# Choosing the experts inside attention's plan, turned rows kept for the shared experts, and a token table in bf16 batches

## What was changed

- The choice of experts goes from `route` into `attend`: 18 steps for the first seven blocks that finish, placed by the plan after the seventh block's output work, and the same 18 steps for the last block behind its gate logits. They are the operations of lines 1247 to 1296 on 28 and on 4 tiles of tokens. ScalarE makes one exponential for each.
- The plan's order of side work (`BESIDE`) and its rules for room on VectorE are changed; one scratch tile is shared with another.
- The turned rows that the gate logits are computed from are stored to memory (`xn_turned`), and `route` loads them as `XT` in one transfer.
- Nine of the 18 experts' weights are loaded in `attend`, once the first choice is made; the rest is loaded in `route`.
- `route` counts by one matmul and a reduction. The token table is built in 8 batches in bf16: VectorE makes the one-hot parts, ScalarE scales them by row and by tile, and TensorE multiplies.

```diff
-PRE = 3
-BESIDE = [("projection", 3), ("output", 0), ("projection", 4), ("projection", 5), ("output", 1), ("projection", 6),
-          ("output", 2), ("projection", 7), ("output", 3), ("output", 4), ("output", 5), ("output", 6),
-          ("output", 7)]
+PRE, EARLY_EXPERTS = 3, 9
+BESIDE = [("projection", 3), ("projection", 4), ("projection", 5), ("projection", 6), ("output", 0), ("output", 1), ("output", 2), ("projection", 7), ("output", 3), ("output", 4), ("output", 5), ("output", 6), ("output", 7)]
...
+        CHOICES, CHOICE_STEPS = [(0, BLOCKS - 1), (BLOCKS - 1, BLOCKS)], 18
...
-            ROOM, hot = 1.9, set(diagonal)
+            ROOM, hot, near = 1.9, set(diagonal), {t + LAG for t in last} | {t + LAG - 1 for t in last}
...
+                load[t + LAG - 1] += 0.3
...
             def fits(t, cost):
-                return load[t] + cost <= ROOM if cost < 1 else load[t] <= 0.7 and load[t + 1] + cost <= 2 * ROOM
+                if cost < 1:
+                    return load[t] + cost <= ROOM
+                return load[t] <= 0.7 and load[t + 1] + cost <= 2 * ROOM and (cost <= ROOM or t + LAG - 1 not in near)
...
+            def choice(g, t):
+                for n in range(CHOICE_STEPS):
+                    t = work(("choice", g, n), t + 3 if n == 1 else t, 1.3)
+                return t
...
+            sp.wait_ge(p_out, len(late) * OUT_DMAS * 16)
+            sp.wait_ge(g_chosen, 1)
+            sp.dma_start(W[:, 0:EARLY_EXPERTS, :],
+                         w["experts"][0:EARLY_EXPERTS].rearrange("e p n -> p e n")).then_inc(weights_in, 16)
...
+                    if t == at["x2T", j, DC - 1, "take"]:
+                        pool.wait_ge(spare_used, place["x2T", j, DC - 1] + 1)
+                        nc.gpsimd.dma_start(turned[:, :, y_blocks[j]], oT).then_inc(xT_kept, 16)
...
+            def exp_logits(g):
+                act.wait_ge(g_ex_in, g + 1)
+                ex = choosing[g][0]
+                nc.scalar.activation(ex, ex, ACT.Exp).then_inc(g_ex_rdy, 1)
...
+                    qn, rb = p_qn.rearrange(HEAD_COLS, d=HD), p_f.rearrange(HEAD_COLS, d=HD)
...
+                        if j:
+                            dve.wait_ge(xT_kept, 16 * j)
...
+            def choose(g, n):
...
+                if n == 0:
+                    if upto == BLOCKS:
+                        dve.wait_ge(o_xn_kept, 16 * BLOCKS)
+                    then(red(mx, logits[:, tiles, :], AX.X, ALU.max))
+                    tt(ex, logits[:, tiles, :], mx[:, :, None].to_broadcast(all16), ALU.subtract).then_inc(g_ex_in, 1)
+                if n == 1:
+                    dve.wait_ge(g_ex_rdy, g + 1)
+                    then(red(tot, ex, AX.X, ALU.add))
+                    then(nc.vector.reciprocal(tot, tot))
+                    then(tt(orig, ex, tot[:, :, None].to_broadcast(all16), ALU.mult))
...
+                    if part == 4 and m == 1:
+                        then(tt(chosen[:, tiles, :], one0, one1, ALU.add))
+                        dve.sem_inc(g_chosen, 1)
...
+        counts = psum[:, 1, :].rearrange("p (t e) -> p e t", e=EXPERTS)
+        tokens = psum[:, 2, 0:2 * E_TILES]
+        TT, BATCHES, BATCH_BUFS = 4, TILES // 4, 4
+        HITS, ALL = ET + 2 * E_TILES, ET + 3 * E_TILES
+        take = carve(pairs[:])
+        hits = [take([P, TOP, TT, ALL], BF16) for _ in range(BATCH_BUFS)]
+
+        def parts_of(k):
+
+            hit = hits[k % BATCH_BUFS]
+            return hit[:, :, :, 0:ET], hit[:, :, :, HITS:], hit[:, :, :, ET:ET + E_TILES], hit[:, :, :, ET + E_TILES:HITS]
...
+            sp.dma_start(W[:, EARLY_EXPERTS:, :],
+                         w["experts"][EARLY_EXPERTS:].rearrange("e p n -> p e n")).then_inc(weights_in, 16)
...
-            for i in range(XN_BUFS, BLOCKS):
-                sp.wait_ge(x_rdy, (i - XN_BUFS + 1) * DC)
-                sp.dma_start(xn[:, i % XN_BUFS], kept[i]).then_inc(xn_in[i % XN_BUFS], 16)
-            sp.dma_start(W[:], w["experts"].rearrange("e p n -> p e n")).then_inc(weights_in, 16)
+            sp.dma_start(XT[:], xn_turned).then_inc(turned_in, 16)
...
+            act.wait_ge(const_in, 16 * CONSTS)
+            for k in range(BATCHES):
+                own, of_tile, by_row, by_tile = parts_of(k)
+                act.wait_ge(hit_rdy, 2 * k + 1)
+                nc.scalar.activation(by_row, of_tile, ACT.Copy, scale=index[:, 0:1])
+                for t in range(TT):
+                    done = nc.scalar.activation(by_tile[:, :, t, :], of_tile[:, :, t, :], ACT.Copy,
+                                                scale=float(k * TT + t))
+                done.then_inc(pair_rdy, 1)
...
+            then(red(first[:], counts, AX.X, ALU.add))
+            then(nc.vector.tensor_scalar(count[:], first[:], float(ET - 1), None, ALU.add))
+            then(nc.vector.tensor_scalar(count[:], count[:], ET.bit_length() - 1, None, ALU.logical_shift_right))
+            then(nc.vector.tensor_copy(n_tiles[:], count[:]))
...
+            then(tt(pos, one[:], place[:, None, :, :].to_broadcast(both16), ALU.mult))
+            then(red(slotf[:], pos, AX.X, ALU.add))
...
+            for k in range(BATCHES):
+                own, of_tile, by_row, by_tile = parts_of(k)
+                tiles = slice(k * TT, (k + 1) * TT)
                 dve.wait_ge(pair_used, k + 1)
-                row = one_hot[k % PAIR_BUFS]
-                nc.vector.tensor_scalar(row[:, 0:ET], column[:], within[:, n, t:t + 1], None, ALU.is_equal)
-                nc.vector.tensor_scalar(row[:, ET:PAIR], tile_start[:], tile_at[:, n, t:t + 1], index[:, t:t + 1],
-                                        ALU.is_equal, ALU.mult).then_inc(pair_rdy, 1)
+                tt(of_tile, numbers[:, None, None, 0:E_TILES].to_broadcast(places),
+                   tile_at[:, :, tiles, None].to_broadcast(places), ALU.is_equal).then_inc(hit_rdy, 1)
+                tt(own, numbers[:, None, None, :].to_broadcast(rows), within[:, :, tiles, None].to_broadcast(rows),
+                   ALU.is_equal).then_inc(hit_rdy, 1)
...
+            dve.wait_ge(pair_used, BATCHES + BATCH_BUFS)
+            then(nc.vector.tensor_copy(low_part[:], tokens[:, 0:E_TILES]))
+            then(nc.vector.scalar_tensor_tensor(out=token[:], in0=tokens[:, E_TILES:2 * E_TILES], scalar=float(P),
+                                                in1=low_part[:], op0=ALU.mult, op1=ALU.add))
...
+            nc.tensor.matmul(psum[:, 1, :], ones[:], chosen[:].rearrange("p t e -> p (t e)"), start=True,
+                             stop=True).then_inc(count_rdy, 1)
...
-            for k in range(TOP * TILES):
+            for k in range(BATCHES):
                 pe.wait_ge(pair_rdy, k + 1)
-                row = one_hot[k % PAIR_BUFS]
-                nc.tensor.matmul(tokens, row[:, 0:ET], row[:, ET:PAIR], start=(k == 0),
-                                 stop=(k == TOP * TILES - 1)).then_inc(pair_used, 1)
+                pe.wait_ge(hit_rdy, 2 * k + 2)
+                for n in range(TOP):
+                    for t in range(TT):
+                        hit = hits[k % BATCH_BUFS][:, n, t, :]
+                        last = nc.tensor.matmul(tokens, hit[:, 0:ET], hit[:, ET:HITS],
+                                                start=(k == 0 and n == 0 and t == 0),
+                                                stop=(k == BATCHES - 1 and n == TOP - 1 and t == TT - 1))
+                last.then_inc(pair_used, 1)
```

More of the change, by code:

```diff
@@ L424, in project, with attend @@
     return within
-def attend(nc, w, W, X, V, logits, xn_rows, psum, q_parts, k_parts, rows, rows_in, x_in, p_outq, p_outk, lo_rdy, parts_out, consts,
-           const_in, within):
+def attend(nc, w, W, X, V, one, chosen, weight, xn_rows, xn_turned, psum, q_parts, k_parts, rows, rows_in, x_in, p_outq, p_outk, lo_rdy, parts_out, consts,
+           const_in, within, weights_in):
     with ExitStack() as ctx:
@@ L562, in plan @@
                     again = i + Y_BUFS
+                    for g, (_, upto) in enumerate(CHOICES):
+                        if i == upto - 1:
+                            choice(g, ends[kind])
                     assert again >= BLOCKS or at["yT", i, DC - 1, "take"] <= last[begins[y_blocks[again]]] + TURN
@@ L594, in attend @@
         p_f = p_raw[:, :, 0:QK]
[L595 removed]
+        p_ra = arena([P, BT, QK])
         p_sg = p_raw[:, :, QK + KV:COLS]
+        arena = carve(flat[:, ALL_EXPERTS * EW - KEPT:])
         y = arena([P, Y_BUFS, BT, DIM])
@@ L601, in attend, with choice_tiles @@
         wo = arena([P, DC, DIM])
+        logits, outT = arena([P, TILES, EXPERTS]), arena([P, BLK])
         gw = sb("o_gw", [P, DC, EXPERTS])
+        g_bias, g_order = sb("g_bias", [P, EXPERTS]), sb("g_order", [P, EXPERTS])
+        g_before = sb("g_before", [P, GROUPS * GROUPS])
+        PG = EXPERTS // GROUPS
+        def choice_tiles(space, tiles):
+            take = carve(space)
+            return ([take([P, tiles, EXPERTS]) for _ in range(6)] + [take([P, tiles, GROUPS, GROUPS]) for _ in range(2)]
```

(129 more changed lines are left out.)

128 lines of the change are left out of this document (32 added, 96 removed).

## The computation

```python
def attention(x):                      # x: (2, 2048, 256), 16 heads of 16, 4 key heads
    q, k, v, v_g = x @ Wq.T, x @ Wk.T, x @ Wv.T, sigmoid(x @ Wg.T)
    v = v * v_g
    q, k = rotary(rms_norm(q)) * q_gain, rotary(rms_norm(k))
    a1 = causal_softmax(q1 @ k1.T / sqrt(8)) @ v1      # the two halves of a head
    a2 = causal_softmax(q2 @ k2.T / sqrt(8)) @ v2
    return concat([a1 - lam * a2, a1 + lam * a2]) @ Wo.T

def ffn(xf):                           # 4096 tokens of 256, 16 experts of 128
    orig = softmax(xf @ gate_w.T)
    scores = orig + gate_b
    group_scores = top_k(scores.reshape(T, 4, 4), 2).sum(-1)
    scores = where(in_best_two_groups, scores, -inf)
    idx = top_k(scores, 2)[1]
    weights = take_along_axis(orig, idx)
    y = sum_over_two(weights * (silu(xf @ We1 + be1) * (xf @ We3 + be3) @ We2 + be2))
    z = silu(xf @ ws1 + bs1) * (xf @ ws3 + bs3) @ ws2 + bs2
    return y + z

x = x + attention(layernorm(x))
x = x + ffn(layernorm(x))
```

## Baseline

| what | value |
|---|---|
| median of 3 executions | 1472.22 us (1471.19 to 1473.8) |
| the profiled execution, its time and its span | 1471.19 us, span 1469.4 us |
| PE, DVE, ACT, POOL busy | 1270.1, 681.6, 1176.4, 201.8 us |
| 1130 to 1162 us (end of `attend`): PE, DVE, ACT busy | 16.25, 12.86, 0.55 us |
| 1162 to 1193 us: PE, DVE, ACT busy; granted TensorE clock | 14.66, 22.65, 9.40 us; 0.70 |
| 1193 to 1227 us: PE, DVE, ACT busy; granted TensorE clock | 27.83, 33.52, 0.00 us; 0.57 |
| 1262 to 1386 us: PE, DVE, ACT busy; granted TensorE clock | 120.02, 71.06, 92.30 us; 0.97 |

### Profiler output for the unedited kernel

The page is one execution under the profiler, slowest core; times in us unless marked ns, Lnnn a source line. Parts: engine busy times, 40 slices in busy tenths (PEclk is TensorE's granted clock), DMA queues, the critical chain, the costliest instruction groups (busy, mean ns, idle before and its releaser), DMA issues. The chain is left out here.

```text
span 1469.4 us, 26989 instructions
## 1 busy us (share of the span) xinstructions
PE 1270.1 (86%) x10064; PEld 564.0 (38%) x10064; DVE 681.6 (46%) x1524; ACT 1176.4 (80%) x1400; POOL 201.8 (14%) x249
## 2 busy tenths in 40 slices
PE   4458998999999999889999899999987467999897
PEld 2223332333223233323333223333222357888554
DVE  4637336522542641567522642223211496666376
ACT  2359999999999999989999999999997113888210
POOL 2300000100010100001000100000000003555475
PEclk8769999999999999999999999999999666999999
DMA  5463223423332410233322443032100271556454
GB/s 149 148 186 111 83 62 74 129 58 73 73 90 55 117 54 18 65 109 127 104 58 58 115 101 72 16 73 69 33 1 1 91 301 60 161 156 154 105 156 130
DMA packets 77311, 139.50 MB, mean 95 GB/s; under 512 B 22848, under 2 KB 46928, under 8 KB 75024
## 3 DMA queue, kind: packets, MB, share of 16 engines
q1 hardware_dynamic: 57568, 95.28, 23.0%
q0 software_dynamic: 14944, 41.65, 10.0%
q10 hardware_dynamic: 4688, 1.06, 0.3%
HBM read 98.08 MB, written 39.85 MB: 94 GB/s over the span
## 5 line engine op out<-in xcount | busy, mean ns | idle before, releaser
L697 ACT ACTIVATE a_probs<-psum 128x1024 f32<-128x1024 f32 x1088 | 1017.0, 1045 | 24.7 <-PE psum L980 15.3
L1005 PE MATMUL psum<-a_probs,V 128*32 128x512 f32 (+3 forms) x5120 | 583.9, 542 | 15.3 <-DVE a_outT L744 8.8
L980 PE MATMUL psum<-q_rows,k_rows 32*128 32x512 f32 (+3 forms) x2560 | 277.5, 448 | 74.7 <-ACT a_probs L697 65.8
L738 DVE TENSOR_TENSOR a_probs<-a_probs,a_cap 128x1024 f32<-128x1024 f32 (+1 forms) x160 | 161.5, 1012 | 372.0 <-ACT a_probs L697 371.1
L980 PEld LDWEIGHTS psum<-q_rows,k_rows 32*128 32x128 f32 x2560 | 116.3, 183 | 349.0 <-ACT a_probs L697 268.1
L1005 PEld LDWEIGHTS psum<-a_probs,V 128*32 128x32 f32 x5120 | 111.8, 108 | 171.6 <-issue 127.6
L1429 ACT COPY work<-W 128x770 f32 x80 | 66.7, 834 | 59.8 <-DVEq L1458 41.7
L652 POOL DMA_DIRECT2D q_parts<-p_outq x40 | 21.1, 535 | 658.3 <-DVEq L878 658.1
L1419 POOL DMA_INDIRECT work<-xn_rows,token x80 | 75.8, 948 | 121.9 <-POOLq L1126 69.2
L1513 PE MATMUL psum<-e_xsT,work 128*128 128x128 f32 x640 | 88.8, 282 | 0.2
L1513 PEld LDWEIGHTS psum<-e_xsT,work 128*128 128x128 f32 x640 | 78.6, 193 | 6.0 <-issue 3.0
(11 more groups left out here) (182 smaller groups left out, 1092.7 us busy)
## 6 DMA issues: line engine op xcount, KB each, us to landing
q_rows<-q_parts SPq DMA_DIRECT2D x256, 64.0 KB, 2.5
k_rows<-k_parts SPq DMA_DIRECT2D x64, 256.0 KB, 5.1
q_parts<-p_outq POOLq DMA_DIRECT2D x56, 256.0 KB, 4.1
k_rows<-k_parts SPq DMA_DIRECT2D x64, 192.0 KB, 3.6
sorted_y<-work SPq DMA_DIRECT2D x80, 128.0 KB
k_rows<-k_parts SPq DMA_DIRECT2D x64, 128.0 KB, 2.4
W<-experts SPq DMA_DIRECT2D x1, 6930.0 KB, 26.4
X<-x SPq DMA_DIRECT2D x8, 512.0 KB, 11.2
```

Of the source, the lines that this page charges most:

```text
L697: nc.scalar.activation(probs[:, u % P_BUFS], psum[:, s * 2:s * 2 + 2, :], ACT.Exp, scale=SCALE).then_inc(exp_rdy, 1)
L738: done = nc.vector.tensor_tensor(squares, squares, cap[:, None, None, :].to_broadcast([P, REP, len(pieces), P]), ALU.min)
L980: done = nc.tensor.matmul(out[:, at_:at_ + BLK - lo], k_rows[TILE_ROWS[head], i * P:(i + 1) * P], q_rows[TILE_ROWS[head], lo:BLK], start=( ...
L1005: done = nc.tensor.matmul(psum[head * VC:(head + 1) * VC, ACC, lo:BLK], V4[:, b * QT + i, k, V_AT[h]:V_AT[h] + VC], probs[:, u % P_BUFS, h ...
```

## A guess before measuring

ScalarE's exponentials bind until about 1130 us, then a serial VectorE chain from last logits to token table. 1472.2 - 68 + 36 + 10 + 0.6 is 1451, less 1 for the order: 1450 us, between 1440 and 1459 in 8 of 10.

## On the chip

The kernel now needs 1.8% less time.

The kernel with the change takes 1444.88 us (median; 1442.79 to 1447.04) where the kernel before takes 1471.74 on the same chip: a ratio of 0.982 (95% interval 0.9806 to 0.9835), 26.9 us less. The predicted time was 1450, its range 1440 to 1459.

A forecast was written before the change was run, and what follows sets the result against it.

The forecast's parts named there:

- Seven blocks' choices under the exponentials are free: Attention: seven blocks' part of the choice moves under ScalarE's exponentials; one more exponential costs ScalarE about 0.6 us.
- The rival that would have ended at 1483 us: Attention: new steps and order delay VectorE, ScalarE waits about 1.8 us at each, 33 us in all; slower: chance 0.03.
- The last block's choice: 10 us foreseen: End of attention: some 40 dependent operations on 128x64 elements, a copy of that size taking 0.22 us, add about 10 us.
- The routing stage: 36 us foreseen: Routing from its block's start, constants to owners and token: 36 us where there were 68.
- constants 6 foreseen: Start of the routing stage: five small constants land after about 6 us.
- counts and ranks 7: Routing, after the constants: rank matmuls on a TensorE that has been idle, about 7 us with the counts.
- places and slots 4.5: Routing: places and slots take 4.5 us of the 7.3 us they and the tile counts took before.
- owners and tokens 3.5: Routing, beside the table's 15 us: owners and token add 3.5 us.
- The table's 15 us: Token table in routing, before 30.6 us: eight batches of 640 and 1024 elements give 15 us, ScalarE about as much beside.
- 1 us for the new order of the side work: Attention: new order may move ScalarE's 22 us of idling either way; 1 us is taken off for it.
- The weights were to land before the table ends: Routing: the experts' weights, half of them loaded early, should land before the token table ends.
- That an idle TensorE would be slower was foreseen: Routing's rank matmuls: 3.56 us before, now on a TensorE that has been idle, so about 7 us with the counts.

## Afterwards

### Why the prediction was right, and where its terms were off

**The main cause.** The stretch between the last logits and the token list was serial on VectorE and lay on the path that sets the end. The routing stage in it went from 68.2 us (1162.39 to 1230.59) to 34.6 (1168.31 to 1202.95); at the end of attention the last block's choice came in for 9.3. Three things left the stage, and each was put back alone into the kernel after the change, which takes 1444.88 us: with the old table of 64 pairs it took 1457.7 (+12.8), with the rows reloaded and turned in the routing stage 1462.0 (+17.2), with the whole choice at the end of attention (and the weights out of the constants' way) 1459.7 (+14.9).

These sum to 44.9, more than the 26.9 won, because two of them ran side by side before: the transposes of the reloaded rows (TensorE) ended at 1189.3 and the choice (VectorE) at 1189.3 as well.

```profile
1183.62 5.69 PE L1346 MATMUL psum<-r_ident,work 128*128 128x128 f32 x32 [11.24 <-DMA work<-xn_rows]
```

```profile
1188.65 0.69 DVE L1291 TENSOR_TENSOR r_chosen<-flat 128x512 bf16<-128x512 f32 x1
```

Taking out only one of the two leaves the other in place: with the reload alone put back, or the choice alone, the kernel was some 11 or 13 us faster than the kernel before, no more than the new table's 12.8 by itself.

**Seven blocks' choices under the exponentials are free: right.** The prediction charged 0.6 us for one more exponential and nothing else. From the first exponential to the last it is 1041.7 us where it was 1041.2, and ScalarE's idle time before them is 24.3 against 24.7. With the new order kept and the whole choice moved to the end it was 1039.9 and 1041.6 in two kernels, so in these traces the hidden steps cost 2 us at most. The rival that would have ended at 1483 us, ScalarE held up for 1.8 us at each of the new steps, did not occur.

**The last block's choice: 10 us foreseen, 9.3 measured.** Some 40 operations on 64 elements a partition or fewer follow each other every 0.1 to 0.26 us, but for one wait for the exponential. This is the price of the hiding: an eighth of the tokens costs 9.3 us where all of them took 24.5 with the whole choice at the end, since an operation on an eighth of the elements still takes a third of the time (0.22 us for 64, 0.69 for 512).

**The routing stage: 36 us foreseen, 34.6 measured.** Piece by piece: constants 6 foreseen and 5.0 measured, counts and ranks 7 and 6.8, places and slots 4.5 and 4.1, table 15 and 15.0, owners and tokens 3.5 and 3.8. In the table VectorE sets the pace, as the prediction had it: it is busy 14.97 us of 15.00, ScalarE 12.96, where about 15 were foreseen, and TensorE 9.80. It is 16 operations of 0.82 and 1.22 us in place of 64 pairs of 0.43 us.

**The table's 15 us: the right figure, by luck.** The prediction took eight batches of 640 and 1024 elements at 0.69 us for 512. That is 2.24 us a batch and 17.9 for eight, not 15, and would have made the forecast 1453. A batch came every 1.87 us: its operations took 0.82 and 1.22 us, less than in proportion to the 0.69, and each started some 0.08 us before the one ahead of it had ended.

**Fewer operations or 16-bit data.** On VectorE the gain is that of fewer, larger operations and not of 16-bit data: the bf16 comparison of 1024 elements, one of whose operands repeats each element along the row, took 1.22 us, on the line that f32 operations draw (0.69 us for 512 elements, 1.48 for 1280). The Trainium skill, in "VectorE: DVE Perf Modes", section "What auto-detection actually checks", has the faster mode of a two-operand operation only where every tensor is 16-bit with a step of one; an operand that repeats has none, and the trace agrees (1.22 us, no faster than f32). On TensorE it may be otherwise. The 64 pairs in f32 kept it busy too, by the profile without a gap, in the kernel before:

```profile
1200.29 27.63 PE L1367 MATMUL psum<-work 128*128 128x80 f32 x128 [6.17 <-DVE work L1326]
```

In bf16 it is busy 9.80 us. No run has the batches in f32, so it is not shown that VectorE's larger operations would have won the 12.8 us without the smaller type on TensorE.

**The step that the prediction did not have: the boundary between attention and routing.** By the two traces it took 1.9 us before, when TensorE's sequencer came last, and 0.4 after, where TensorE ends at 1158.3 and the choice covers the 9.6 us behind it. That is 1.5 us of gain nobody had counted.

**The term that isn't shown: 1 us for the new order of the side work.** The exponentials' stretch is no shorter than before (+0.6). By the traces the order matters in another way, as room for the choices. From the first exponential to the copy of the last logits it is 1070.9 us with the old order and no choices (the kernel before), 1069.6 and 1070.4 with the new order and the whole choice at the end, 1070.5 with the new order and the choices (the kernel after), and 1076.8 with the old order and the choices. The last is one trace; that kernel took 1449.06 us in the median, 4.2 more than the kernel after, with intervals that overlap, so the times alone leave it open.

**The weights were to land before the table ends: right, and not thanks to the early half.** With all 6.9 MB loaded behind the constants they landed in 21.7 us, and the kernel took 1446.39 us, 1.5 more than the kernel after the change and inside the intervals.

**The sum.** By the two traces, in us: routing −33.6, last choice +9.3, boundary −1.5, exponentials +0.6, the tail of attention from the last exponential to the logits −0.9, experts and all behind them −0.8, and −1.5 ahead of the first exponential, in a stage that the change leaves alone: −28.4, the difference of the two spans (1469.4 and 1441.0; the medians differ by 26.9). Of the exponentials and the tail only the sum, −0.3, is to be read: three kernels with the same attention have 1038.9 to 1041.7 us for the exponentials and 1070.5 to 1070.7 for both together. Predicted were −22. The mechanism was right, the hit on the table's term was luck, and the 5 us between the predicted time and the measured median come from small terms, the largest of them the 1.5 of the boundary, the 1.4 of the routing stage and the 1.5 whose cause is not known: the first exponential starts at 87.8 us and not 89.4, where the two kernels with the old order in attention have 89.4 and 89.2 and the six with the new one 87.2 to 88.2, so it goes with the order, and why is open.

### What to carry to other kernels

Look for a serial stretch between two busy stages, and ask which of its inputs are ready earlier: work on seven eighths of the tokens hid under a ScalarE that was 98% busy, because VectorE was not (411 of 971 us). Price what cannot be hidden by the number of its operations and not by its share of the data. Where two chains run side by side, take both out or expect little, and don't put a large transfer ahead of small constants in the same queue.

### What the runs showed of the hardware that was not expected

- A 16 KB constant landed 2.8 us after its issue in the kernel after the change, and 10.5 us after it where 3.5 MB of weights had been issued 3.7 us earlier from the same engine; the wait for constants grew from 5.4 to 14.4 us. The Trainium skill, in "DMA: Bandwidth & Descriptors", section "Queues, rings and completion order", gives each issuing row a ring of its own on every DMA engine, whose descriptors are consumed in the order of the ring; here the weights and the constants came from one engine's row, and the trace agrees (10.5 against 2.8 us).
- The 31 rank matmuls took 5.79 us in a window with a granted clock of 0.61, after TensorE had stood idle for 15 us, and 3.56 where they came right behind transposes of the rows. That an idle TensorE would be slower was foreseen, but not that taking work off it gives back 2.2 us of what the reload's removal wins. The loss is not the same each time: after the same 15 us idle they took 6.03 us with the old table, 4.78 with the old order and 4.58 with all the weights late, there at a granted clock of 0.78.
- Comparisons of 640 and 1024 bf16 elements with a repeated operand took 0.82 and 1.22 us: here 16-bit data alone won VectorE nothing.
